# A split of the convolution's columns from chunk 38 on, a shared sum, and a normalisation chain with fewer steps

### What does this kernel compute?

```python
def _gn(v, G=16, eps=1e-5):                # groups of two channels
    ...
    return ((g - m) / jnp.sqrt(s + eps)).reshape(v.shape)

def _L0_conv_ref(x, alpha, w):
    Y = _frft2d(x.astype(jnp.complex64), alpha, alpha)    # 2D fractional Fourier transform
    out = jnp.concatenate([jnp.abs(Y), jnp.angle(Y) / PI], axis=1)
    return jnp.einsum('oc,bchw->bohw', w, out)            # mix of 64 planes into 32

def _L1_conv_ref(x, weight):               # circular 5 x 5 convolution, 32 to 32 channels,
    xp = jnp.pad(x, ..., mode='reflect')   # by FFT on a padded image, padding cut off again
    ...

x = x + _L0_conv_ref(_gn(x), alpha, w)
x = x + _L1_conv_ref(_gn(x), weight)
```

### Which lines change?

It has three parts. The chain of the second normalisation is put into fewer steps (its links are at steps 0, 0, 1, 2, 3 of the chain in place of 0, 1, 2, 3, 4), and the convolution starts two steps earlier. From chunk 38 on, columns are split into even and odd ones: differences of even and odd columns and of rows, and weights that are sums of neighbouring taps, replace five taps of 512 columns by eight products of 256 columns in each group and pass. The column part that both output phases share goes to a bank of its own (banks 1, 2, 3). For these chunks ScalarE writes even and odd columns apart, VectorE makes all differences, GpSimd the low parts; the group that both halves share is evicted once into a buffer (ScalarE, then VectorE), ahead of the differences in VectorE's order, and VectorE adds it and the rest to the output. For the last two images the sums of taps are formed by GpSimd and scaled by VectorE.

The diff, without its changes to loads, waits and the plain list of semaphores:

```diff
@@ -59,10 +59,16 @@
     MIX = C + 6
     STAT2 = MIX + NU // 2
-    CONV = STAT2 + 7
+    CONV = STAT2 + 5
     ALONE = (B - 1) * NU
     FIRST, LAST = -10, CONV + 2 * B * NCHUNK + 1
+    FAST = 38
+    HW, FW = WP // 2, 3 * (WP // 2) - 1
+    PITCH = FW + HW
     with ExitStack() as ctx:
         def sb(name, shape, dt=F32):
...
@@ -174,6 +181,33 @@
         def copies(u):
             return {0: ((0, 0, 1, 0),), 1: ((3, NBLK, 0, 0),), NU - 2: ((2, NBLK, 1, 3),), NU - 1: ((1, NBLK, 0, 3),)}.get(u, ())
+        def plain(k):
+            return k if k is not None and k < FAST else None
+        def fast_at(n, ago):
+            for late in range(2):
+                k = chunk_at(n, ago - late)
+                if k is not None and k >= FAST and (k % NCHUNK == 0) == late:
+                    return k
+            return None
+        raw_flat = raw[:, :, :, :, :].rearrange("p s c k w -> p (s c k w)")
+        fastx = [raw_flat[:, at:at + 6 * PITCH].rearrange("p (k n) -> p k n", k=6) for at in (2 * NB * W, 2 * NB * W + 6 * PITCH - HW)]
+        fast_odd = split[:, :, :, :, :, :, :].rearrange("p a t f c k w -> p (a t f c k w)")[:, 0:24 * (HW - 1)]\
+            .rearrange("p (s t k n) -> p s t k n", s=2, t=2, k=6)
+        shared = fold[:, :, 0].rearrange("p a c k w -> p a (c k w)")
+        def tap_sums(b):
+            home = raw[:, 1].rearrange("p c k w -> p (c k w)") if b == B - 2 else sq[:, 1].rearrange("p i j w -> p (i j w)")
+            return home[:, 0:6 * P].rearrange("p (r s n) -> p r s n", r=3, s=2)
+        def conv_sums(b):
+            home = raw[:, 0].rearrange("p c k w -> p (c k w)") if b == B - 2 else sq[:, 0].rearrange("p i j w -> p (i j w)")
+            return home.bitcast(F16)[:, 0:12 * P]\
+                .rearrange("p (t r s n) -> p t r s n", t=2, r=3, s=2)
         def stored(unit):
             mine = range(unit % SLOTS, unit + 1, SLOTS)
...
@@ -359,6 +400,18 @@
                 pool.wait_ge(S["xc_extra"], k + 1)
                 G.tensor_tensor(buf[:, 2:5:2, :], buf[:, 2:5:2, :], buf[:, 1:4:2, :], ALU.subtract).then_inc(S["xc_dif"], 1)
+            def fast_lo(k):
+                pool.wait_ge(S["xc_hi"], k + 1)
+                G.tensor_tensor(conv_in[:, k % 2, 1], fastx[k % 2][:, :, 0:WP], conv_in[:, k % 2, 0], ALU.subtract)\
+                    .then_inc(S["xc_lo"], 1)
+                pool.wait_ge(S["fx_hi"], k - FAST + 1)
+                G.tensor_tensor(fast_odd[:, k % 2, 1], fastx[k % 2][:, :, WP:FW], fast_odd[:, k % 2, 0], ALU.subtract)\
+                    .then_inc(S["fx_lo"], 1)
+            def sum_taps(b):
+                pool.wait_ge(S["ws_raw"], b - (B - 3))
+                G.tensor_tensor(tap_sums(b), convw_raw[:, :, 2:KT:2, :], convw_raw[:, :, 1:KT:2, :], ALU.add).then_inc(S["ws_sum"], 1)
             def chunk_lo(k):
                 pool.wait_ge(S["xc_hi"], k + 1)
                 for i in range(3):
...
@@ -515,6 +570,34 @@
                 A.activation(x1t[:, k % 2, 0:CB, 1:1 + W], x1t[:, k % 2, 0:CB, 1:1 + W], ACT.Identity,
                              bias=gn2[:, b % 2, 12:13], scale=gn2[:, b % 2, 11:12]).then_inc(S["xc_n"], 1)
+            def normalise_fast(k):
+                b, buf, f = k // NCHUNK, x1t[:, k % 2, 0:CB], fastx[k % 2][:, 0:CB]
+                bias, scale = gn2[:, b % 2, 12:13], gn2[:, b % 2, 11:12]
+                act.wait_ge(S[f"xc_in{k % 2}"], loads(k, 2))
+                act.wait_ge(S["gn2_done"], b + 1)
+                act.wait_ge(S["fold_done"], NPAIRS - WIDE // 2)
+                act.wait_ge(S["ws_ready"], 1)
+                wait(act, "fx_lo", k - FAST - 1)
+                A.activation(f[:, :, 0:W // 2], buf[:, :, 1:1 + W:2], ACT.Identity, bias=bias, scale=scale)
+                A.activation(f[:, :, FW + 1:FW + 1 + W // 2], buf[:, :, 2:2 + W:2], ACT.Identity, bias=bias, scale=scale)
+                A.activation(f[:, :, HW - 2:HW], buf[:, :, W - 1:2:4 - W], ACT.Identity, bias=bias, scale=scale)
+                A.activation(f[:, :, FW:PITCH:HW - 1], buf[:, :, 2:W - 1:W - 4], ACT.Identity, bias=bias, scale=scale)\
+                    .then_inc(S["xc_n"], 1)
+            def fast_hi(k):
+                act.wait_ge(S["fx_dif"], k - FAST + 1)
+                act.wait_ge(S["s1_mm"], NCH)
+                act.wait_ge(S["cv_mm"], 3 * k - 3)
+                A.copy(conv_in[:, k % 2, 0], fastx[k % 2][:, :, 0:WP]).then_inc(S["xc_hi"], 1)
+                A.copy(fast_odd[:, k % 2, 0], fastx[k % 2][:, :, WP:FW]).then_inc(S["fx_hi"], 1)
+            def shared_out(k):
+                b = k // NCHUNK
+                act.wait_ge(S["cv_mm"], 3 * k + 1)
+                wait(act, "cv_free", 2 * k - 2)
+                A.activation(shared[:, k % 2], psum[:, 6, :], ACT.Identity, bias=gn2[:, b % 2, 8:9], scale=gn2[:, b % 2, 9:10])\
+                    .then_inc(S["fx_mid"], 1)
             def chunk_hi(k):
                 act.wait_ge(S["xc_dif"], k + 1)
                 wait(act, "cv_mm", 3 * k - 3)
...
@@ -779,6 +867,49 @@
                 dve.wait_ge(S["x1_done"], u + 1)
                 V.bn_stats(bst2[:, u % NU, :], res[:, s].rearrange("p j w -> p (j w)")).then_inc(S["st2_done"], 1)
+            def fast_columns(k):
+                f, n = fastx[k % 2], k - FAST + 1
+                odd_columns, even = f[:, 0:CB, 0:HW], f[:, 0:CB, FW:PITCH]
+                dve.wait_ge(S["xc_n"], k + 1)
+                V.tensor_tensor(f[:, 0:CB, HW:WP], even, odd_columns, ALU.subtract)
+                V.tensor_tensor(f[:, 0:CB, WP:FW], even[:, :, 1:HW], odd_columns[:, :, 0:HW - 1], ALU.subtract).then_inc(S["fx_col"], 1)
+                dve.wait_ge(S["fx_col"], n)
+                V.tensor_tensor(f[:, 5, 0:FW], f[:, 2, 0:FW], f[:, 3, 0:FW], ALU.subtract).then_inc(S["fx_extra"], 1)
+                V.tensor_tensor(f[:, 0, 0:FW], f[:, 0, 0:FW], f[:, 1, 0:FW], ALU.subtract)
+                dve.wait_ge(S["fx_extra"], n)
+                V.tensor_tensor(f[:, 2:5:2, 0:FW], f[:, 2:5:2, 0:FW], f[:, 1:4:2, 0:FW], ALU.subtract).then_inc(S["fx_dif"], 1)
+            def fast_shared(k):
+                b, n = k // NCHUNK, k - FAST + 1
+                dve.wait_ge(S["fx_mid"], n)
+                both = shared[:, k % 2].rearrange("p (c n) -> p c n", c=2)
+                V.scalar_tensor_tensor(both, psum[:, 1:2, 0:W].to_broadcast([P, 2, W]), gn2[:, b % 2, 9:10], both,
+                                       ALU.mult, ALU.add).then_inc(S["fx_both"], 1)
+            def fast_rows(k, h):
+                b, n = k // NCHUNK, k - FAST + 1
+                dve.wait_ge(S["cv_mm"], 3 * k + 2 + h)
+                dve.wait_ge(S["fx_both"], n)
+                dve.wait_ge(S[f"cv_out{h}"], 32 * k)
+                to = outs[:, h].rearrange("p j (i c) -> p c j i", c=2)
+                own = psum[:, 5 + 2 * h, :].rearrange("p (c j i) -> p c j i", c=2, j=2)
+                half = psum[:, 2 + h:3 + h, 0:W].rearrange("p o (j i) -> p o j i", j=2).to_broadcast([P, 2, 2, W // 2])
+                V.scalar_tensor_tensor(to, own, gn2[:, b % 2, 9:10], shared[:, k % 2].rearrange("p (c j i) -> p c j i", c=2, j=2),
+                                       ALU.mult, ALU.add).then_inc(S["fx_side"], 1)
+                dve.wait_ge(S["fx_side"], 2 * n - 1 + h)
+                V.scalar_tensor_tensor(to, half, gn2[:, b % 2, 9:10], to, ALU.mult, ALU.add).then_inc(S["cv_free"], 1)
+            def sum_homes(b):
+                dve.wait_ge(S["fold_done"], NPAIRS - 4 - WIDE // 2)
+                wait(dve, "ang_done", NCH if b == B - 1 else 0)
+            def sum_weights(b):
+                g, to = gn2[:, b % 2], conv_sums(b)
+                dve.wait_ge(S["ws_sum"], b - (B - 3))
+                V.tensor_scalar(to[:, 0], tap_sums(b), g[:, 14:15], None, ALU.mult).then_inc(S["ws_hi"], 1)
+                dve.wait_ge(S["ws_hi"], b - (B - 3))
+                V.scalar_tensor_tensor(to[:, 1], tap_sums(b), g[:, 14:15], to[:, 0], ALU.mult, ALU.subtract).then_inc(S["ws_ready"], 1)
             def pad_x1(k):
                 buf = x1t[:, k % 2]
                 dve.wait_ge(S["xc_n"], k + 1)
...
@@ -841,7 +972,12 @@
                 V.tensor_scalar(g[:, 9:10], g[:, 13:14], 1.0 / (W_SCALE * X_SCALE), None, ALU.mult).then_inc(S["link2"], 1)
                 link2(V.reciprocal(g[:, 14:15], g[:, 13:14]), b, 11)
                 link2(V.tensor_tensor(convw_raw[:, 2], convw_raw[:, 0], convw_raw[:, 1], ALU.add), b, 12)
-                link2(V.tensor_scalar(g[:, 14:15], g[:, 14:15], W_SCALE, None, ALU.mult), b, 13)
+                if b >= B - 2:
+                    sum_homes(b)
+                ins = V.tensor_scalar(g[:, 14:15], g[:, 14:15], W_SCALE, None, ALU.mult)
+                link2(ins, b, 13)
+                if b >= B - 2:
+                    V.tensor_copy(g[:, 6:7], g[:, 14:15]).then_inc(S["ws_raw"], 1)
             def weights(b):
                 g, to = gn2[:, b % 2], convw[:, b % 2]
...
@@ -862,16 +998,15 @@
                     var1(set_at(n, -4))
                 if stat2_at(n, 0) is not None:
```

(106 more changed lines are left out.)

### What did one profiled run look like?

One profiled execution on the slowest core, in us unless ns is written; L12 is line 12 of the kernel. 1 busy time (PEld: TensorE's weight loads), 2 busy tenths in 40 slices (PEclk: granted clock), 3 DMA queues, 4 the chain that ended last, 5 costly groups with the idle time before them and its releaser, 6 DMA issues.

```text
span 1804.6 us, 24946 instructions
## 1 busy us (share of the span) xinstructions
PE 1679.5 (93%) x8296; PEld 856.1 (47%) x8296; DVE 1321.2 (73%) x1807; ACT 1300.6 (72%) x1800; POOL 1299.9 (72%) x1120
## 2 busy tenths in 40 slices
PE   2989999988997799999999999999999989999998
PEld 1334444444554455555555555555555534444443
DVE  7687877889899999777789998777789744443111
ACT  1488888887888899767779898777788952234443
POOL 1477777777778898878777888878778873346563
PEclk8899999999998899999999999999999999999999
DMA  4123223278763337777743337767532379963432
GB/s 139 37 72 104 90 86 106 92 254 293 267 221 119 100 123 245 243 259 271 245 144 123 123 124 274 252 242 262 202 122 93 117 255 329 336 212 117 126 120 79
DMA packets 225487, 316.55 MB, mean 175 GB/s; under 512 B 17776, under 2 KB 159312, under 8 KB 225360
## 3 DMA queue, kind: packets, MB, share of 16 engines
q1 hardware_dynamic: 225360, 314.96, 51.7%
HBM read 179.77 MB, written 134.74 MB: 174 GB/s over the span
## 4 chain that ended last, share of the span: by engine, by line
PE 67%; DVE 15%; ACT 8%; issue 6%; POOL 4%; DMA 0%; ACTq 0%; SPq 0%; DVEq 0%
PE psum L1011 31%; PE psum L956 12%; PE psum L967 11%; PE psum L990 10%; ACT L508 2%; DVE trf L747 2%; DVE pol L770 2%; ACT Z L483 2%; DVE sq L759 1%; DVE bst L581 1%; DVE Z L741 1%; PE psum L978 1%; ACT pol L508 1%; ACT sq L497 1%; POOL conv_in L366 1%
## 5 line engine op out<-in xcount | busy, mean ns | idle before, releaser
L1011 PE MATMUL psum<-conv_in,convw 128*128 128x512 f16 x2880 | 640.4, 379 | 10.6 <-DVE Gfull L793 6.7
L1011 PEld LDWEIGHTS psum<-conv_in,convw 128*128 128x128 f16 x2880 | 276.9, 96 | 367.8 <-issue 33.7
L967 PE MATMUL psum<-Grow,split 128*128 128x512 f16 x1536 | 367.0, 390 | 41.4 <-DVE Z L741 34.2
L366 POOL TENSOR_TENSOR conv_in<-x1t,conv_in 128x520 f16<-128x520 f32 x192 | 243.7, 1296 | 76.9 <-ACT conv_in L521 76.9
L990 PE MATMUL psum<-Gcol,Z 128*128 128x254 f16 (+1 forms) x2208 | 277.2, 272 | 2.0 <-issue 2.0
L528 ACT ACTIVATE Gfull<-psum,gn 128x512 f32<-128x512 f32 x128 | 99.0, 774 | 244.7 <-PE psum L1011 162.8
L386 POOL TENSOR_TENSOR sq<-sq,pol 128x512 f32<-128x512 f32 x128 | 171.9, 1343 | 134.3 <-ACT sq L504 134.2
L967 PEld LDWEIGHTS psum<-Grow,split 128*128 128x128 f16 x1536 | 151.2, 101 | 235.6 <-issue 73.4
L956 PE MATMUL psum<-arena,mixw 128*128 128x512 f32 x512 | 244.2, 605 | 18.1 <-issue 17.3
L990 PEld LDWEIGHTS psum<-Gcol,Z 128*128 128x128 f16 x2208 | 215.2, 98 | 65.0 <-issue 31.0
L741 DVE TENSOR_TENSOR Z<-psum,Z 128x1024 f16<-128x1024 f32 x128 | 155.9, 1218 | 116.4 <-ACT Z L483 116.3
(11 more groups left out here) (159 smaller groups left out, 2451.2 us busy)
## 6 DMA issues: line engine op xcount, KB each, us to landing
pol_dram<-pol SPq DMA_DIRECT2D x128, 512.0 KB, 2.9
arena<-pol_dram SPq DMA_DIRECT2D x128, 512.0 KB, 5.7
x1t<-x_dram SPq DMA_DIRECT2D x64, 640.0 KB, 4.9
raw<-x SPq DMA_DIRECT2D x64, 512.0 KB, 4.3
arena<-x SPq DMA_DIRECT2D x128, 256.0 KB, 5.3
x_dram<-arena SPq DMA_DIRECT2D x256, 128.0 KB, 2.9
out<-Gfull SPq DMA_DIRECT2D x256, 128.0 KB, 2.2
Zmid<-Z SPq DMA_DIRECT2D x184, 2.0 KB
```

The costliest lines, as they stand in the source:

```text
L366: ins = G.tensor_tensor(conv_in[:, k % 2, 1, rows], x1t[:, k % 2, rows], conv_in[:, k % 2, 0, rows], ALU.subtract)
L967: ins = T.matmul(psum[:, f, :], split[:, k, xt, f, c, kb, :], Grow[:, gt, kb].rearrange("p i r -> p (i r)"), start=(kb, xt, gt) == terms[0 ...
L1011: ins = T.matmul(psum[:, 5 + n, :], convw[:, b % 2, wt, (0, 2, 1)[n], kx, :], conv_in[:, k % 2, xt, blocks, 4 - kx:4 - kx + W], start=(kx, ...
```

### How long did it take before?

| | before |
|---|---|
| median of 3 runs | 1805.37 us (1804.88 to 1806.43) |
| profiled execution, its own time | 1806.39 us |
| its span | 1804.6 us, mean granted TensorE clock 0.981 |
| TensorE matmuls, busy | 1679.5 us (93%), 8296 |
| TensorE weight loads, busy | 856.1 us (47%) |
| VectorE, busy | 1321.2 us (73%), 1807 instructions |
| ScalarE, busy | 1300.6 us (72%), 1800 |
| GpSimd, busy | 1299.9 us (72%), 1120 |
| DMA | 316.55 MB, mean 175 GB/s |
| convolution's matmuls (L1011) | 2880, 640.4 us busy |

### What was predicted before the run?

TensorE set the pace before; after the split VectorE, with its hand-overs, was to hold a chunk at about 8.5 us. Gains of 22, 8 and 4 us less about 4 us of cost gave 30 us: 1775 us, range 1757 to 1794.

### Did it help?

Change in run time: +0.37%.

The changed kernel takes 1811.75 us (median of 11 runs, 1807.68 to 1816.12), beside 1805.43 us before (1803.67 to 1807.51, 11 runs). The ratio is 1.0037, 95% interval 1.0029 to 1.0045: slower by 0.4%, where 30 us less were forecast.

The account below looks back on a forecast made before the run.

Parts of the forecast that it names:

- TensorE's time of a chunk: Convolution from chunk 38 on: 72 matmuls of 0.11 us need 7.9 us, 1.8 us less; 47 us over 26 chunks if TensorE stays the limit.
- VectorE's load sets the pace: 18 chunks outside the mixing: VectorE needs about 8.4 us, differences 4.5 of it; chunk about 8.5 us, 1.2 gained each, 22 us.
- The strongest way to the other side: Differences run at the fold's slow rate; VectorE needs 13 us a chunk, 18 chunks lose 3.3 us each, near 1865 us; slower 0.08.
- Weights, sums of taps and chain: Ahead of chunk 48: the weights' sums and the shorter, denser chain cost about 4 us.
- Mixing chunks: Eight chunks while the last image is mixed, with added TensorE and VectorE work and DMA near full: 1 us gained each, 8 us.
- The earlier start: Convolution starts two steps earlier, putting work into steps where TensorE waits: 4 us gained.

### Why was the prediction wrong?

Forecast were 1775 us (1757 to 1794) and a gain of 30 us; the kernel takes 1811.75 us, 6.3 us more than before. The column split alone costs 10.8 us (1816.05 against 1805.22 us), while the shorter chain and the earlier start alone gain 4.0 us (1801.19 us). The split costs instead of gaining for two reasons. Its shorter TensorE work did not shorten a chunk: at the end a chunk takes 9.62 us where 8.5 were forecast, because a closed ring of waits through ScalarE and VectorE sets the pace. And VectorE's new work stalled TensorE where the last image's weights are written, 14.3 us in four chunks. Of the 36 us between forecast and result the pace makes about 18 (3.8 us gained in the last 15 chunks, where 22 were forecast for 18), the weights and sums about 15 (18.6 us lost in place of 4) and the mixing about 5 (2.8 gained in place of 8): an estimate from the profiled executions, 2 us above the whole.

- **TensorE's time of a chunk, 7.9 us in place of 9.75: right.** 256-column matmuls start every 0.11 us, and in a run without the ring, described below, a chunk took 7.93 us.
- **VectorE's load sets the pace, 8.5 us a chunk, 22 us gained in 18 chunks: the step that failed, and the largest part of the miss.** The single operations were sized well: the differences took 3.8 us where 4.5 were assumed, and VectorE is busy 7.2 us of a chunk. But the pace was taken from the load of the busiest engine. It is set by a ring through ScalarE and VectorE in which every link waits for the one before: rounding 2.15, normalising the next chunk 2.35, evicting the shared group 0.79, shared sum 0.67, differences 3.66, together 9.62 us, against 9.75 us before. That gained 2.1 us in 14 chunks. The ring was shown by two runs in which GpSimd subtracted only 8 columns of a block, so that most low parts were left out: in the order of the changed kernel the pace stayed at 9.51 us; with normalising moved ahead of rounding and the loads issued earlier it fell to 7.93 us (1790.2 us in all). The new order and the earlier loads were not parted from each other at that setting.
- **The strongest way to the other side, VectorE's differences slowed beside GpSimd, 1865 us: a real mechanism, in other places than forecast.** In the changed kernel it does not hold the pace at the end, since the ring itself keeps VectorE's differences and GpSimd's subtractions apart. Every edit that opened the ring with GpSimd's whole work brought them together: with normalising first two differences grew from 0.92 and 0.82 us to 1.70 and 2.23 us, and the kernel took 1830.8 us, 1821.4 us with early loads besides; with the differences ahead of the shared sum one grew to 2.25 us, and it took 1820.9 us. So the ring is not a mere slip of order: with normalising first and early loads VectorE is full at 9.45 us a chunk. The split has no order among those tried that beats the kernel before while GpSimd does its whole part.
- **Weights, sums of taps and chain, 4 us: mis-sized.** Chunks 45 to 48 took 14.3 us more than with the chain alone, and chunk 31 took 4.3 us more. VectorE, in whose order the shared sum stands behind the new weights, was held from 1639.1 to 1649.5 us, and TensorE waited 9.9 us. Writing the low weights took 3.65 us in place of 2.22, beside GpSimd's sums of taps, and scaling those sums took 5.6 us beside GpSimd's subtractions. With these subtractions cut short the scalings took 1.6 us and the four chunks 46.3 us in place of 55.2: so GpSimd's subtractions account for 8.9 of the 14.3 us, 3.9 us of it in VectorE's own writing (6.5 in place of 10.4 us); where the rest goes is not shown. The prediction had no such term here. It isn't the shorter chain's loss: with the old chain chunks 44 to 48 lost 10 us to the split as well.
- **Mixing chunks, 1 us each and 8 us in all: 2.8 measured.** The first two ran at TensorE's 14.8 us; then they took 16 to 18 us, with TensorE waiting for the units' loads, at a DMA share of 0.96 and 330 GB/s. The stretch of seven chunks took 113.5 us, and with GpSimd's work nearly gone 114.6 us, so it is not GpSimd. That DMA is the limit fits the rows, but no run changed the transfers.
- **The earlier start, 4 us: right**, 4.0 and 4.3 us in two comparisons, though only for start and shorter chain together.

### What carries over to other kernels?

When work is moved from a full engine to ones with room, busy time is not enough: follow one item through the engines' in-order queues until it meets itself, and add the links. A sum near the old pace means that the gain is gone, however idle each engine is. And price VectorE's operations on SBUF twice, alone and in turn with GpSimd, before an order is opened that lets them meet. Once-only work counts too where a PSUM eviction stands behind it: here 10.4 us of writing weights and sums made TensorE wait 9.9 us.

### What was not expected of the hardware?

The same subtraction on VectorE, 645 columns of float32, took 0.82 us alone and 2.23 us when GpSimd ran a subtraction of its own (with normalising first and early loads); it ended 0.70 us after GpSimd's had ended, and GpSimd's took 2.2 us in place of 1.60. The Trainium skill, SBUF — State Buffer, section "SBUF: two separate sides", says that VectorE and GpSimd contend for one pair of ports by an exclusive lock, which a VectorE operation with two SBUF inputs needs too when GpSimd's operation reads SBUF; by that rule, the traces agree: the one that came second waited for the whole of the other's instruction. VectorE's additions from PSUM stayed at 0.75 us beside GpSimd. A scaling with a single tensor input, 768 columns from float32 to fp16, was held up too: 3.33 us beside GpSimd's subtraction, 0.60 us with that cut short.

TensorE's clock fell after long waits: behind the wait of 9.9 us the first nine matmuls of 256 columns took 1.87 us up to the start of the next group, 0.21 us each, half the pace of 0.11 us, which is the lower of its two levels (1.2 and 2.4 GHz). The granted clock was 0.58 from 1650.3 to 1655 us, and 0.50 from 1621.8 to 1626 us, behind a wait of 5.1 us. Waits of 1.5 us in every chunk, from 1700 us on, left it at 1.00. The length of one wait does not tell it alone: with the differences ahead of the shared sum the matmuls behind a wait of 2.5 us were slowed, nine in 1.55 us, and with normalising first those behind a wait of 3.0 us were not, nine in 0.99 us.
